# Second attention's weight products moved out of the setup, and the outer norm done by group

**Trace summary.** How to read it: one execution, slowest core, us unless ns; L and a number is a source line. 1 busy time by engine, 2 the same in 40 slices (tenths; PEclk the granted TensorE clock), 3 DMA queues, 4 the chain that set the end, 5 groups by cost and what they waited for, 6 DMA issues and landing times.

```text
span 966.9 us, 19805 instructions
## 1 busy us (share of the span) xinstructions
PE 918.2 (95%) x7207; PEld 742.7 (77%) x7207; DVE 650.3 (67%) x1784; ACT 727.5 (75%) x1314; POOL 425.2 (44%) x547
## 2 busy tenths in 40 slices
PE   5989999999999999999999999999999999998884
PEld 5867777777777777777888888778888877897773
DVE  3955656566665656656878777787787686777354
ACT  3368888888888888888787788877877878666552
POOL 4532322232332223354545544554455444477653
PEclk7589999999999999999999999999999999999897
DMA  9089999990000000010000000000000001133355
GB/s 279 1 211 144 216 145 137 7 6 2 1 1 1 1 1 1 12 31 26 17 16 21 23 24 23 18 24 14 18 20 24 17 18 43 36 87 81 91 180 189
DMA packets 109374, 53.40 MB, mean 55 GB/s; under 512 B 39610, under 2 KB 103568, under 8 KB 109280
## 3 DMA queue, kind: packets, MB, share of 16 engines
q1 hardware_dynamic: 100320, 40.68, 30.6%
q0 software_dynamic: 4720, 9.33, 2.9%
q10 hardware_dynamic: 4240, 2.13, 0.9%
HBM read 22.73 MB, written 29.39 MB: 54 GB/s over the span
## 4 chain that ended last, share of the span: by engine, by line
PE 67%; DVE 18%; ACT 3%; issue 2%; DMA 2%; POOL 2%; SPq 0%; POOLq 0%; DVEq 0%
PE two_banks L961 10%; PE attn_ops L1002 10%; PE attn_ring L979 5%; PE attn_ring L981 5%; PE attn_ring L992 5%; PE attn_ring L980 5%; PE attn_ring L946 4%; PE attn_ring L947 4%; PE attn_ring L948 4%; PE attn_ring L336 3%; DVE z L79 3%; PE attn_ring L1754 2%; ACT attn_V L718 2%; PE attn_ring L325 2%; DVE attn_total L787 1%
## 5 line engine op out<-in xcount | busy, mean ns | idle before, releaser
L718 ACT COPY attn_V<-attn_ring 64x512 f32<-64x512 f32 x512 | 297.4, 581 | 109.7 <-PE attn_ring L981 102.3
L639 POOL TENSOR_TENSOR attn_P<-attn_P,attn_inv 128x1024 f32<-128x1024 f32 x63 | 120.1, 1906 | 214.2 <-DVE attn_inv L789 213.9
L705 ACT COPY attn_G<-attn_ring 128x512 f32<-128x512 f32 x256 | 141.0, 598 | 15.0 <-PE attn_ring L948 4.5
L946 PE MATMUL attn_ring<-s_hi,A_hi 128*128 128x256 f32 x512 | 147.5, 288 | 3.8 <-ACT attn_V L718 1.7
L947 PE MATMUL attn_ring<-s_lo,A_hi 128*128 128x256 f32 x512 | 142.7, 279 | 0.0
L948 PE MATMUL attn_ring<-s_hi,A_lo 128*128 128x256 f32 x512 | 142.6, 278 | 0.0
L777 DVE TENSOR_REDUCE attn_top<-two_banks 128x16 f32<-128x1024 f32 x64 | 78.1, 1220 | 85.7 <-PE two_banks L961 85.7
L1002 PEld LDWEIGHTS attn_ops<-attn_V,attn_PT 128*64 128x64 f32 x2048 | 110.5, 137 | 22.4 <-issue 12.6
L1002 PE MATMUL attn_ops<-attn_V,attn_PT 128*64 128x128 f32 x2048 | 125.9, 276 | 0.0
L961 PE MATMUL two_banks<-attn_G,hT 128*64 128x512 f32 x512 | 124.0, 605 | 0.7 <-ACT attn_G L705 0.7
L946 PEld LDWEIGHTS attn_ring<-s_hi,A_hi 128*128 128x128 f32 x512 | 97.3, 190 | 8.2 <-issue 5.4
(11 more groups left out here) (215 smaller groups left out, 1926.1 us busy)
## 6 DMA issues: line engine op xcount, KB each, us to landing
moe_rows<-moe_blank SPq DMA_DIRECT2D x1, 17680.0 KB, 108.6
attn_G<-moe_rows SPq DMA_DIRECT2D x71, 65.0 KB, 2.0
attn_P<-moe_back SPq DMA_DIRECT2D x16, 256.0 KB, 4.2
set_x<-in_x ACTq DMA_DIRECT2D x4, 512.0 KB, 16.4
c_in<-in_ctx SPq DMA_DIRECT2D x16, 128.0 KB, 2.2
ff_x<-in_x SPq DMA_DIRECT2D x16, 128.0 KB, 2.1
out<-y SPq DMA_DIRECT2D x8, 256.0 KB, 2.3
moe_back<-attn_G POOLq DMA_INDIRECT x71, 2.5
```

The lines of the kernel that those rows point to most:

```text
L639: nc.gpsimd.tensor_tensor(pr[:], pr[:], inv[p][:].unsqueeze(2).to_broadcast([P, H, S]), ALU.mult).then_inc(s_P, 1)
L705: nc.scalar.copy(out, ring[bank_of[t]][:]).then_inc(s_free, 1)
L718: ins = nc.scalar.copy(V[n % 2][rows, 2 * p + b, QC * c:QC * c + QC, :], ring[bank_of[t]][rows, :])
L946: nc.tensor.matmul(out, A_hi[:, h, :], s_hi_buf[u][:], start=True, stop=False)
```

**Old kernel.**

| | before |
|---|---|
| median of three runs | 965.43 us |
| the profiled execution's own time | 968.68 us |
| its span | 966.9 us |
| PE busy | 918.2 us, 95% |
| ACT busy | 727.5 us, 75% |
| DVE busy | 650.3 us, 67% |
| POOL busy | 425.2 us, 44% |
| mean granted TensorE clock | 0.969 |
| chain that ended last | PE 67%, DVE 18%, ACT 3% |

**Computes.**

```python
x = x + xcond(layernorm(x), cond_1024[:, None, :], ctx_1024, ...)   # layernorm(x): the "outer norm"
x = x + ffn(layernorm(x), router_w, w1, w2)                         # 8 experts, 2 of them per token

def xcond(x, t, context, ...):                # 16 heads of 64
    h1 = adaln(x, t, norm1_w, norm1_b)        # layernorm(x) * (1 + scale(t)) + shift(t)
    x = mha(h1, h1, attn1_wq, attn1_wk, attn1_wv, attn1_wo, attn1_bo) + x
    h2 = adaln(x, t, norm2_w, norm2_b)
    x = mha(h2, context, attn2_wq, attn2_wk, attn2_wv, attn2_wo, attn2_bo) + x
    h3 = adaln(x, t, norm3_w, norm3_b)
    return glu_ff(h3, ff_w1, ff_b1, ff_w2, ff_b2) + x
```

**Change tried.** The setup makes only the first attention's products; its input loads are put in another order, `x` goes straight into `y`, and only groups 0 to 2 are normalised there. The second attention's 14 jobs become one per body in bodies 1 to 14 (the second body to the fifteenth), in the ring's fourth bank, so all bodies have a ring of three banks. The second's weights are loaded in pieces of 512 columns into room that the expert weights `e2` take later. The fill of the DRAM table of rows stays where it was and its second part comes after those loads. Groups 3 to 15 get their outer norm in the bodies: statistics in body n for group n + 3, normalised in body n + 1.

```diff
--- before.py
+++ after.py
     def load_weights(self, sp):
         sp.dma_start(self.w2[:], self.inputs["ff_w2"].rearrange("(c p) d -> p c d", p=P)).then_inc(self.s_load, 16)
+        sp.dma_start(self.stage[:], self.inputs["ff_w1"]).then_inc(self.s_stage, 16)
+
+    def load_second(self, sp):
         sp.dma_start(self.e2[:], self.inputs["e_w2"].rearrange("e (c p) d -> p e c d", p=P)).then_inc(self.s_load, 16)
...
-    def count_turn(job, n, start):
+    def count_turn(job):
         t = len(turn_of)
         turn_of[job] = t
-        bank_of[t] = t % RING if n < FF_FROM else (t - start) % (RING - 1)
+        bank_of[t] = t % (RING - 1)
...
             intake.load_context(sp, 1, 1)
+            second.load(sp, 0)
+            second.load(sp, 1)
             ff.load_weights(sp)
             ff.load_x(sp, 0)
             ff.load_x(sp, 1)
             moe.fill(sp)
+            for i in range(2, 8):
+                second.load(sp, i)
+            moe.fill_places(sp)
+            sp.wait_ge(second.s_full, second.JOBS)
+            ff.load_second(sp)
...
+                if n < NG - 3:
+                    pool.wait_ge(s_x_steps, 4 * n + 3)
+                    nc.gpsimd.tensor_tensor(xrstd[:], xvar[:], mem["neg_half"][:, 0:2], ALU.pow).then_inc(s_x_rstd, 1)
...
+                if 1 <= n <= second.JOBS:
+                    second.keep(act, n - 1)
...
+            def input_statistics(k):
+
+                done = 4 * (k - 3)
+                dve.wait_ge(mem["x_loaded"][[b > 2 * k for _, b in mem["x_pieces"]].index(True)], 16)
+                for t in range(2):
+                    ins = nc.vector.bn_stats(xstats[:, t, :], y[:, 2 * k + t, :])
+                ins.then_inc(s_x_steps, 1)
+                dve.wait_ge(s_x_steps, done + 1)
+                for t in range(2):
+                    ins = nc.vector.bn_aggr(xmv[:, t, :], xstats[:, t, :])
+                ins.then_inc(s_x_steps, 1)
+                dve.wait_ge(s_x_steps, done + 2)
+                nc.vector.tensor_scalar(xvar[:], xmv[:, :, 1], EPS, None, ALU.add).then_inc(s_x_steps, 1)
+
+            def input_normalised(k):
+
+                dve.wait_ge(s_x_rstd, k - 2)
+                for t in range(2):
+                    ins = nc.vector.tensor_scalar(y[:, 2 * k + t, :], y[:, 2 * k + t, :], xmv[:, t, 0:1], xrstd[:, t:t + 1],
+                                                  ALU.subtract, ALU.mult)
+                ins.then_inc(s_x_steps, 1)
+                dve.wait_ge(s_x_steps, 4 * (k - 3) + 4)
...
+                if 1 <= n < NG - 2:
+                    input_normalised(n + 2)
...
+                if 1 <= n <= second.JOBS and not second.turns(n - 1):
+                    second.keep_low(dve, n - 1)
...
                 subtract(n, 1)
                 if n > 0 and intake_b:
                     intake_b.modulate(dve, kb, kb % 2)
+                if n < NG - 3:
+                    input_statistics(n + 3)
...
                 if f == 0:
-                    pe.wait_ge(s_free, last_of_shared + 1)
+                    pe.wait_ge(second.s_hi, second.JOBS)
+                    pe.wait_ge(second.s_lo, second.products_before(second.JOBS))
+                if 1 <= n <= second.JOBS:
+                    second.multiply(pe, n - 1)
...
+        TURN = {}
+        for job in [("T", 0, c) for c in range(TB)] + [("T", 1, c) for c in range(TB)] + [("A", 0, i) for i in range(AB)] + \
+                [("T", 2, c) for c in range(TB)] + [("A", 1, i) for i in range(AB)]:
+            TURN[job] = len(TURN)
...
+        def load_x(sp, i):
+            a, b = x_pieces[i]
+            sp.dma_start(y[:, a:b, :], inputs["x"][a:b].rearrange("t p d -> p t d")).then_inc(s_x[i], 16)
 
         @block.sync
         def _(sp):
-            for a in range(2):
-                for m, n in enumerate(("wq", "wk", "wv")):
-                    sp.dma_start(w_in[a][m][:], inputs[f"attn{a + 1}_{n}"]).then_inc(s_w[a][m], 16)
-                sp.dma_start(wo[a][:], inputs[f"attn{a + 1}_wo"].rearrange("(h p) d -> p h d", p=P)).then_inc(s_w[a][3], 16)
+            load_x(sp, 0)
+            sp.dma_start(w_in[0][:], inputs["attn1_wq"]).then_inc(s_w[0], 16)
+            sp.dma_start(w_in[1][:], inputs["attn1_wk"]).then_inc(s_w[1], 16)
+            load_x(sp, 1)
+            sp.dma_start(w_in[2][:], inputs["attn1_wv"]).then_inc(s_w[2], 16)
+            sp.dma_start(wo[:], inputs["attn1_wo"].rearrange("(h p) d -> p h d", p=P)).then_inc(s_w[3], 16)
+            load_x(sp, 2)
+            load_x(sp, 3)
...
-            low_parts(0, 1)
+            normalised(0)
+            following.statistics(dve, 0)
+            following.normalised(dve, 0, 0)
             dve.wait_ge(s_rowsT, 1)
...
+            low_parts(0)
+            following.modulate(dve, 0, 0)
             dve.wait_ge(s_bias, 1)
             nc.vector.tensor_copy(mem["bias"][:], misc[0][:, 0:3 * D]).then_inc(s_mod, 1)
-            dve.wait_ge(s_mod, 1)
-            following.normalised(dve, 0, 0)
+            normalised(1)
             following.statistics(dve, 1)
-            low_parts(1, 0)
-            following.modulate(dve, 0, 0)
             following.normalised(dve, 1, 1)
-            low_parts(1, 1)
+            low_parts(1)
...
+            transposed(0)
+            transposed(1)
+            pe.wait_ge(s_cond0, 16 * 8)
+            pe.wait_ge(s_cond, 16 * 4)
+            nc.tensor.transpose(misc[0][:, 0:NROW], rows[:], ident[0:NROW, 0:NROW]).then_inc(s_rowsT, 1)
+            pe.wait_ge(s_free, TURN["T", 1, TB - 1] + 1)
+            multiplied(0, wT[1], wT[0])
+            pe.wait_ge(s_cT, 1)
+            for i in range(3):
+                for c in range(2):
+                    o = BATCH * (2 * i + c)
+                    ins = nc.tensor.matmul(misc[1][:, o:o + BATCH], nw[:, i, D * c:D * c + D], rowsT[:, 0:BATCH],
+                                           start=True, stop=True)
+            ins.then_inc(s_emb, 1)
+            pe.wait_ge(s_ones, 1)
+            nc.tensor.matmul(misc[0][:, 0:3 * D], ones[:], biases[:].rearrange("a b d -> a (b d)"),
+                             start=True, stop=True).then_inc(s_bias, 1)
+            following.transpose_tokens(pe, 0, 0)
+            transposed(2)
+            pe.wait_ge(s_free, TURN["T", 2, TB - 1] + 1)
+            pe.wait_ge(s_w[3], 16)
+            multiplied(1, wT[2], wo)
...
+class SecondWeights:
+
+
+    JOBS = 14
+    FACTOR = (64 ** -0.5, 1.0)
+
+    def __init__(self, nc, ctx, sizes, mem, inputs, ff):
+        def sem(n):
+            return ctx.enter_context(nc.semaphore(f"second_{n}"))
+
+        self.nc, self.mem, self.inputs, self.D = nc, mem, inputs, sizes["D"]
+        self.PB = BANK // P
+        room = ff.e2[:].rearrange("p e c d -> p (e c d)")
+        self.given = [room[:, BANK * i:BANK * i + BANK] for i in range(2)]
+        self.turned = [room[:, BANK * (2 + i):BANK * (3 + i)] for i in range(2)]
+        self.bank = None
+        self.s_given = [sem(f"given{i}") for i in range(2)]
+        self.s_full = sem("full")
+        self.s_hi = sem("hi")
+        self.s_lo = sem("lo")
+
+    def turns(self, j):
+
+        return j % 4 < 2 if j < 8 else (j - 8) % 3 == 0
+
+    def product_of(self, j):
+
+        return (0, j % 4 - 2, j // 4) if j < 8 else (1, (j - 8) % 3 - 1, (j - 8) // 3)
+
+    def sides(self, j):
+
+        if self.turns(j):
+            i = j % 4 if j < 8 else 0
+            return self.given[i], self.turned[i if j < 8 else (j - 8) // 3]
+        return (self.turned[1], self.turned[0]) if j < 8 else (self.turned[(j - 8) // 3], self.given[1])
+
+    def products_before(self, j):
+
+        return sum(not self.turns(i) for i in range(j))
+
+    def heads_of(self, j, low):
+
+        product, par, c = self.product_of(j)
+        PB, w = self.PB, self.mem["attn"][1][2 * product + low]
+        if product:
+            return w[:, par, PB * c:PB * c + PB, :]
+        return w[:].rearrange("p (n two) d -> p n two d", two=2)[:, PB * c:PB * c + PB, par, :]
+
+    def load(self, sp, i):
+
+        name, c, side, after = (("wq", 0, 0, 0), ("wk", 0, 1, 0), ("wq", 1, 0, 1), ("wk", 1, 1, 2), ("wv", 0, 0, 5),
+                                ("wo", 0, 1, 6), ("wv", 1, 0, 9), ("wo", 1, 1, 11))[i]
+        if after:
+            sp.wait_ge(self.s_full, after)
+        source, to = self.inputs[f"attn2_{name}"], self.given[side]
+        if name == "wo":
+            source = source.rearrange("(h p) d -> p h d", p=P)[:, self.PB * c:self.PB * c + self.PB, :]
+            to = to.rearrange("p (h d) -> p h d", d=self.D)
+        else:
+            source = source[:, BANK * c:BANK * c + BANK]
+        sp.dma_start(to, source).then_inc(self.s_given[side], 16)
+
+    def multiply(self, pe, j):
+
+        nc, D, half = self.nc, self.D, 64
+        left, right = self.sides(j)
+        if j > 0:
+            pe.wait_ge(self.s_hi, j)
+        if self.products_before(j):
+            pe.wait_ge(self.s_lo, self.products_before(j))
+        if self.turns(j):
```

(214 more changed lines are left out.)

17 lines of the change are left out of this document (3 added, 14 removed).

**Outcome.** The edit hardly moved the run time (+0.38%).

The changed kernel took 969.99 us (median of seven runs, 966.9 to 974.87), the kernel before 967.4 us (seven runs, 965.1 to 969.81). The ratio is 1.0038, 95% interval 1.0021 to 1.0054: slower by 0.4%, where I had forecast 959.5 us.

What follows compares the result with a forecast made beforehand. The setup was taken as serial and TensorE as busy throughout each 21.18 us body. 965.4 - 23 (setup) + 6.5 (jobs) + 9.5 (ring) = 958.4 us, with 1 us for new waits said as 959.5 us; range 952 to 967 us.

Steps and rivals of the forecast that it cites:

- What leaves the setup leaves the path: Setup, serial before the bodies: it ends at 29 us, a gain of about 23 us.
- 32 products take some 6 us: Setup's first half: its eight last jobs, 32 products, take some 6 us at a clock of 0.57 to 0.73.
- A job of four operations takes 0.47 us, 14 of them 6.5 us: TensorE in the bodies: 14 added jobs at full clock, priced from eight transposes in 1.02 us, add 6.5 us.
- With three banks the third G job stands for 0.55 us, 9 to 10 us in 17 bodies: Bodies 1 to 17: third G job waits about 0.55 us for ScalarE's last values copy, 9 to 10 us in all.
- ScalarE and VectorE have room for the copies and the outer norm: Bodies: ScalarE (17.68 of 21.18 us) and VectorE (12.94) can take copies, low parts and outer norm.
- The way in which I thought it could end slower: 14 bodies: late second weights or norm delaying score reduction, 1 us or more each; 973 us or above; slower by over 0.5%: 0.09.
- the two terms that I had in the sum: Bodies: the 14 jobs on TensorE add 6.5 us, the ring of three banks adds 9.5 us.
- The base: Whole kernel before the change: 965.4 us, the start of the forecast sum.

**Why the prediction was wrong.**

The main cause: two prices in the bodies, each larger than I had put it (9.5 us for the bank, 6.5 us for the jobs), ate the whole gain of the setup. Taking the fourth bank from the ring costs 13.6 us (that alone, in the kernel before, gives 980.65 us against 967.02 us), and TensorE's work for the 14 jobs costs about 11.2 us (without 13 of them the changed kernel takes 959.41 us in place of 969.99 us, and the bodies 10.8 us less). The setup gives 25.1 us in the profiled runs (bodies begin at 26.52 us and not at 51.65 us).

- "What leaves the setup leaves the path" held. The gain of 23 us, with the setup ending at 29 us, was 25.1 us in the profiled run, which ended it at 26.52 us. The 2 us more hang on luck: in that run the first 32 product instructions took 2.06 us. In the changed kernel with the outer norm of groups 3 to 15 left out, whose setup is the same, they took 3.78 us and the setup ended at 29.40 us, a gain of 22.3 us. The granted clock does not tell the two apart, it was 1.00 during both. The way to the 29 us had a misreading: "32 products take some 6 us" was read from a row of 32 instructions in 6.51 us, which are 16 products. What the order of the loads, the norm and the products each gave of the 25.1 us was not measured.
- "A job of four operations takes 0.47 us, 14 of them 6.5 us" is the first step that failed. I priced every job by transposes, and half of the eight transposes in 1.02 us is 0.51 us, not 0.47 us. A transposing job is 4 instructions, 0.59 us on the chain, and lengthens a body by 0.43 us (22.46 against 22.03 us). A product job is 8 instructions for its 4 products, 1.09 us, and lengthens a body by 1.08 us. Six and eight of them make 6 x 0.43 + 8 x 1.08 = 11.2 us. The trace of the kernel before had it: the setup's products stand there with two instructions each (32 for 16 products), as the misread row shows.
- "With three banks the third G job stands for 0.55 us, 9 to 10 us in 17 bodies" is the second. The wait was right, and so was its size at that place: the third G job starts 0.57 us later. But the body goes from 21.18 to 22.03 us, 0.85 us, and the other 0.28 us I had at nothing. In the first half of the body the fourth values job also waits, for the copy of the first, which costs 0.16 us. Behind the G job's wait another 0.12 us are lost, as the first matmul after it takes 0.39 us and not 0.28 us. In the second half the path now goes through ScalarE, with eight copies of 0.58 us and an exponential of 1.06 us in line.
- "ScalarE and VectorE have room for the copies and the outer norm" held. Without the outer norm of groups 3 to 15 the kernel took 971.67 us, and 17 of its bodies together were as long to 0.2 us; with the copies kept and the jobs gone, the bodies were those of the plain ring of three.
- The way in which I thought it could end slower (late pieces of the second weights, or the norm in front of the score reduction, 1 us or more a body) did not occur: the bodies with a job lasted 22.45 to 23.12 us, which the jobs and the ring account for. It ended slower by the two terms that I had in the sum.
- With the measured sizes, 967.4 - 25.1 + 11.2 + 13.6 = 967.1 us, and the profiled pair agrees up to the first scores of body 18, which the changed kernel reaches at 440.97 us and the kernel before at 441.21 us. The measured median is 969.99 us. Of the 2.9 us between, 1.6 us come from the runs that were profiled, as the 25.1 us are read from them: the profiled execution of the kernel before took 968.68 us, 1.3 us above its median, and that of the changed kernel 969.64 us, 0.35 us below its own. Another 1.1 us are the stage from body 18 to the end, 526.8 us long in the changed kernel's profile and 525.7 us in that of the kernel before. But that stage took from 523.9 to 526.8 us in the seven kernels profiled, so the 1.1 us are no more than its scatter, and no run shows that the change causes them. The setup scatters too: it ended at 26.52, 26.53, 27.75, 28.07 and 29.40 us in five profiled kernels that share it, each time 14.1 us (14.7 us in the last) after the first 32 product instructions, which took 2.06 to 3.78 us. Why these are slower in some runs is open. What the setup took in the runs that were not profiled was not recorded.
- The base was off by 2 us: I started from 965.4 us, the median of three runs, and seven runs gave 967.4 us.

In the first body of the changed kernel the granted clock was 0.50. It had fallen to that value between 16 and 18 us, and TensorE then worked from 17.66 to 21.45 us and stood idle to 26.52 us at that clock; it was back at 1.00 after less than 4 us of work in the body. The changed kernel with TensorE's part of the 14 jobs left out shows a fall in idle time: granted 1.00 up to 22 us, TensorE idle from 19.43 to 26.53 us, and 0.50 from 23 us on. The Trainium skill, "TensorE: Matmul & The Clock Gate", section "What's actually happening", says that the throttled clock is the default and activity releases it. The fall in that idle time and the return in the body agree with it.

**What to carry to other kernels.**

Work moved out of a serial setup into a full pipeline is not free there: price it by the instructions that the trace shows for each kind of operation, and not by the cheapest kind. A buffer taken from a ring is a change of its own, and is worth measuring alone: walk the whole period of the ring, at each place comparing the end of the copy that frees a buffer with the start of the job that wants it. A body in which TensorE is shown busy all the time (21.18 of 21.18 us here) can still be a few tenths of a microsecond from being bound by the engine that empties its banks.

**What the runs showed of the hardware that I had not expected.**

- The same 32 product instructions of the setup took 2.06 us in two profiled kernels, 3.41 and 3.42 us in two and 3.78 us in one (272 and 417 ns for one at the median, in the fastest and the slowest), while the windows showed a granted clock of 1.00 for all of them. The end of the setup moved by up to 2.9 us with it.
- VectorE's low copy of 128 x 512 took 0.69 us with one input in PSUM and 2.19 us with both in SBUF, each time beside the same GpSimd multiply.
- A four-operation job of 0.59 us on the chain lengthened its body by only 0.43 us: the transposes that follow it took 0.87 us on the chain in place of 1.02 us.
